# Two attentions and a mixture of experts: queries, keys and values projected with tokens stationary and turned afterwards, first expert weights and gathers issued in the last batch

**Profile.** How to read it: one execution, slowest core, us unless ns; L and a number is a source line. 1 busy time by engine, 2 the same in 40 slices (tenths; PEclk the granted TensorE clock), 3 DMA queues, 4 the chain that set the end, 5 groups by cost and what they waited for, 6 DMA issues and landing times. The chain is left out here.

```text
span 1654.8 us, 28021 instructions
## 1 busy us (share of the span) xinstructions
PE 1514.6 (92%) x10280; PEld 1207.1 (73%) x10280; DVE 881.2 (53%) x2146; ACT 609.4 (37%) x1248; POOL 485.1 (29%) x372
## 2 busy tenths in 40 slices
PE   3899999999998699999999999964899999999997
PEld 3566666666665577786877878854788888888886
DVE  5777677677671547546556365484333333333332
ACT  4044444444466234233333232220333333333432
POOL 4221221221200125234343351211233333333332
PEclk9889999999999799999999999977899999999999
DMA  4725335335420344424444332103852222222221
GB/s 126 135 56 98 81 62 104 82 68 85 90 34 15 132 142 134 120 91 124 116 143 122 95 101 57 14 13 116 287 145 39 38 35 39 39 39 35 38 39 27
DMA packets 96243, 138.84 MB, mean 84 GB/s; under 512 B 10880, under 2 KB 61824, under 8 KB 96112
## 3 DMA queue, kind: packets, MB, share of 16 engines
q1 hardware_dynamic: 76720, 106.89, 24.5%
q0 software_dynamic: 19392, 30.16, 9.9%
HBM read 79.18 MB, written 57.28 MB: 82 GB/s over the span
## 5 line engine op out<-in xcount | busy, mean ns | idle before, releaser
L1913 PE MATMUL ps<-W,xT 128*128 x1206 | 318.4, 399 | 8.6 <-DMA W<-w_scratch 8.3
L471 ACT ACTIVATE prob<-ps 128x512 f32<-128x512 f32 x320 | 188.1, 600 | 223.6 <-PE ps L402 219.1
L1913 PEld LDWEIGHTS ps<-W,xT 128*128 128x128 f32 x1206 | 213.9, 190 | 44.1 <-issue 9.4
L2009 DVE TENSOR_TENSOR h<-sl,ps 128x256 f32<-128x256 f32 x201 | 84.7, 421 | 284.0 <-ACT sl L1979 284.0
L1888 POOL DMA_INDIRECT out<-yo,qs x67 | 106.3, 1587 | 308.1 <-ACT yo L1991 287.6
L552 DVE CUSTOM_DVE_ANT_0 ps<-ps,causal 128x512 f32<-128x512 f32 (+1 forms) x256 | 157.1, 640 | 45.7 <-PE ps L370 44.3
L370 PE MATMUL ps<-kp,qs 128*128 128x512 f32 (+3 forms) x512 | 168.7, 378 | 8.5 <-DVE maxs L552 8.2
L1979 ACT ACTIVATE sl<-ps 128x256 f32<-128x256 f32 x201 | 77.5, 386 | 249.8 <-PE ps L1913 249.8
L370 PEld LDWEIGHTS ps<-kp,qs 128*128 128x128 f32 x512 | 90.8, 194 | 69.1 <-DVE maxs L552 33.4
L396 PE MATMUL ps<-qs,kp 128*128 128x512 f32 (+3 forms) x512 | 137.7, 334 | 1.4 <-DMA qs<-negT 1.4
L78 PE MATMUL ps<-W,hT 128*128 x402 | 129.6, 322 | 0.1
(11 more groups left out here) (263 smaller groups left out, 3464.1 us busy)
## 6 DMA issues: line engine op xcount, KB each, us to landing
W<-w_scratch SPq DMA_DIRECT2D x72, 256.0 KB, 5.9
qk_scratch<-qk SPq DMA_DIRECT2D x24, 512.0 KB, 2.8
qs<-qk_scratch SPq DMA_DIRECT2D x96, 128.0 KB
rt<-in_L_ffn_w SPq DMA_DIRECT2D x24, 384.0 KB, 4.5
w_scratch<-whi SPq DMA_DIRECT2D x24, 384.0 KB, 2.8
w_scratch<-wlo SPq DMA_DIRECT2D x24, 384.0 KB, 2.8
kp<-qk_scratch SPq DMA_DIRECT2D x96, 64.0 KB
x_sb<-in_L_attn_x POOLq DMA_DIRECT2D x8, 512.0 KB, 4.5
```

The costliest lines, as they stand in the source:

```text
L471: nc.scalar.activation(o, w, ACT.Exp, scale=HD ** -0.5).then_inc(exp_done, 1)
L1913: last = nc.tensor.matmul(ps[:, HB + s % 3, :], l, r, start=(n == 0), stop=(n == 5))
L2009: nc.vector.tensor_tensor(h32[s % 2], sl[s % 2], ps[:, HB + s % 3, 256:512], ALU.mult).then_inc(h_ready, 1)
```

**Starting point.**

| what | value |
|---|---|
| time, median of 3 runs | 1660.03 us (1655.04 to 1662.55) |
| profiled execution: its time / its span | 1656.6 us / 1654.8 us |
| busy in the span | PE 92%, PEld 73%, DVE 53%, ACT 37%, POOL 29% |
| mean granted clock of TensorE | 0.966 |
| stages, about | softmax attention 0 to 545 us, linear attention to 1138, experts to the end |
| GpSimd in 0 to 545 us, three operations of `pool_part` | 24 each, 1.28 us each |
| last operation of the routing / first gather issued | 1138.4 us / 1147.76 us |
| DMA share of the 16 engines, 1075 to 1120 us | 0.04 |

**Reference program.**

```python
xn  = layernorm(x)
x   = x + linear_attention(xn, Wq, Wk, Wv, proj, Wo, bo) + ffn(xn)

def ffn(x):                                    # the softmax attention, then the experts
    x = x + attention(rmsnorm(x, g1), wq, wk, wv, wo)
    return x + moe(rmsnorm(x, g2), gate, w1, w2, w3)

def attention(x, wq, wk, wv, wo):              # 16 query heads, 4 key/value heads of 16, causal
    q, k, v = x @ wq, x @ wk, x @ wv           # 256 x 256, 256 x 64, 256 x 64
    q = q * cos + rotate_half(q) * sin
    k = k * cos + rotate_half(k) * sin
    return softmax(q @ k.T / 4, causal) @ v @ wo

def moe(x, gate, w1, w2, w3):                  # 4 experts, the best 2 of each token, hidden size 768
    out = sum(weight_e * ((silu(x @ w1[e]) * (x @ w3[e])) @ w2[e]) for e in chosen)
```

**Modification.** Queries, keys and values come from one projection in which a tile of 128 tokens stands in TensorE and 384 weight columns stream past. VectorE multiplies by cos and by signed sin on the token rows (the halves of a head exchanged by two narrow operations) and copies v; GpSimd adds. TensorE then turns the rotated rows, ScalarE copies the high part and VectorE subtracts to get the low part. The rotated weights are gone. `front` keeps nine pieces and stands earlier and closer in the order. The experts' weights get one region that begins in the memory of the linear attention's weights; the first expert's weights are loaded and the first three gathers issued at the end of the linear attention's block, and the padding rows are filled near its beginning.

```diff
+CW = 512
+WEXP = 2 * (KT * NC + NC) * CW
+NX = 4
...
+def weight_blocks():
+
+
+    first = [(w13_at(h, kt, c), ((h * KT + kt) * NC + c) * CW) for h in range(2) for kt in range(KT) for c in range(NC)]
+    return first + [(w2_at(h, c), W2_AT + (h * NC + c) * CW) for h in range(2) for c in range(NC)]
...
+def gather_rows(pool, xt, xf_d, idx, i, gathered):
+
+    pool.indirect_dma_start(xt[i % NX], None, xf_d, bass.IndirectOffsetOnAxis(ap=idx[:, i:i + 1], axis=0)
+                            ).then_inc(gathered[i % NX], 16)
...
-        rc = sb("rc", [P, 3, S])
-        rs = sb("rs", [P, 3, S])
-        raw = rc[:, 0:KT, :]
+        rc = sb("rc", [P, NJ, WQK])
+        rs = sb("rs", [P, NJ, WQK])
+        qr = sb("qr", [P, NJ, WQK])
+        raw = rc[:].rearrange("p j c -> p (j c)")[:, 0:KT * (WQK + WV)].rearrange("p (k n) -> p k n", k=KT)
...
-            rows_at = (9, 10) if e is not None else (6, 7)
-            front_at = [rows_at[1] + 2 + (7 * n // 2 if e is not None else 3 * n) + k for n in range(NF) for k in range(2)]
+            rows_at = (7, 8) if e is not None else (6, 7)
+            front_at = [rows_at[1] + 2 + 3 * n + k for n in range(NF) for k in range(2)]
...
-                    sp.wait_ge(parts_ready, 3 * f + 1 + i)
-                    sp.dma_start(qk_v[1 - par][:, T, :, :], qk[:, :, T, :].bitcast(F32)).then_inc(parts_stored, 16)
+                    n = rows_of[T]
+                    sp.wait_ge(front_evac, NF * f + KT + NJ + 1 + i)
+                    sp.dma_start(qk_v[1 - par][0:n, T, :, :], qk[0:n, :, T, :].bitcast(F32)).then_inc(parts_stored, 16)
...
-                    elif n < 8:
-
-                        T, rot = T_ORDER[(n - 2) // 2], n % 2
-                        c = T * P + rot * D if T < 2 else WQ + rot * P
-                        w = [wA[i][:, k, c:c + P] for i in range(2)]
-                        last = mm3(nc, bank, w[0], w[1], xrT[0][:, k, :], xrT[1][:, k, :], k == 0, k == KT - 1)
+                    elif n < KT + NJ:
+
+                        j = n - KT
+                        l = [xrT[i][:, k, j * P:(j + 1) * P] for i in range(2)]
+                        w = [wA[i][:, k, :] for i in range(2)]
+                        last = mm3(nc, bank[:, 0:WQK + WV], l[0], l[1], w[0], w[1], k == 0, k == KT - 1)
                     else:
+                        T = T_ORDER[n - KT - NJ]
+                        if n == KT + NJ and not k:
+                            pe.wait_ge(roped, NJ * f + NJ)
                         for j in (2 * k, 2 * k + 1):
-                            for kt in range(KT):
-                                l = [xrT[i][:, kt, j * P:(j + 1) * P] for i in range(2)]
-                                w = [wA[i][:, kt, WQ + WK:] for i in range(2)]
-                                last = mm3(nc, bank[:, j * WV:(j + 1) * WV], l[0], l[1], w[0], w[1],
-                                           kt == 0, kt == KT - 1)
+                            last = nc.tensor.transpose(bank[0:rows_of[T], j * P:(j + 1) * P],
+                                                       qr[:, j, T * P:T * P + rows_of[T]], ident[:])
...
+                if what == "front" and n >= KT + NJ and k:
+                    T = T_ORDER[n - KT - NJ]
+                    r = rows_of[T]
+                    act.wait_ge(front_psum, NF * f + n + 1)
+                    if n == KT + NJ and not first(f):
+                        act.wait_ge(parts_stored, 16 * 3 * f)
+                    nc.scalar.copy(qk[0:r, 0, T, :], front_bank(e, n)[0:r, :]).then_inc(front_hi, 1)
...
-                    elif n < 8:
-                        T, rot = T_ORDER[(n - 2) // 2], n % 2
+                    elif n < KT + NJ:
+                        j = n - KT
                         dve.wait_ge(front_psum, NF * f + n + 1)
-                        if n == KT and not first(f):
-                            dve.wait_ge(parts_ready, 3 * f)
-                        nc.vector.tensor_tensor((rs if rot else rc)[:, T, :], bank, (sin if rot else cos)[:],
-                                                ALU.mult).then_inc(front_evac, 1)
+                        if j == 0 and not first(f):
+                            dve.wait_ge(roped, NJ * f)
+                        qkv = bank[:, 0:WQK].rearrange("p (h c) -> p h c", c=HD)
+                        turned = rs[:, j, :].rearrange("p (h c) -> p h c", c=HD)
+                        nc.vector.tensor_tensor(rc[:, j, :].rearrange("p (h c) -> p h c", c=HD), qkv,
+                                                cos[:, j, :].unsqueeze(1).broadcast_to([P, NH + NKV, HD]), ALU.mult)
+                        for c, o in ((0, 8), (8, 0)):
+                            nc.vector.tensor_tensor(turned[:, :, c:c + 8], qkv[:, :, o:o + 8],
+                                                    sin[:, j, c:c + 8].unsqueeze(1).broadcast_to([P, NH + NKV, 8]), ALU.mult)
+                        nc.vector.tensor_copy(vnew[:, j, :, :], bank[:, WQK:WQK + WV].rearrange("p (g c) -> p g c", c=HD)
+                                              ).then_inc(front_evac, 1)
                     else:
-                        dve.wait_ge(front_psum, NF * f + n + 1)
-                        nc.vector.tensor_copy(vnew[:], bank[:, 0:NJ * WV].rearrange("p (j g c) -> p j g c", j=NJ, c=HD)
-                                              ).then_inc(front_evac, 1)
+                        T = T_ORDER[n - KT - NJ]
+                        r = rows_of[T]
+                        dve.wait_ge(front_hi, NHI * f + n - NJ + 1)
+                        nc.vector.tensor_tensor(qk[0:r, 1, T, :], bank[0:r, :], qk[0:r, 0, T, :].bitcast(F32),
+                                                ALU.subtract).then_inc(front_evac, 1)
...
-                ins = nc.vector.tensor_scalar(raw[:, kt, 0:D + 2 * WV], raw[:, kt, 0:D + 2 * WV],
-                                              g1c[:, kt:kt + 1], None, ALU.mult)
+                ins = nc.vector.tensor_scalar(raw[:, kt, :], raw[:, kt, :], g1c[:, kt:kt + 1], None, ALU.mult)
...
+            nc.vector.tensor_copy(wA[0][:], raw)
...
+            nc.vector.tensor_tensor(wA[1][:], raw, wA[0][:].bitcast(F32), ALU.subtract)
...
-            parts_steps.start(f)
-            for i, T in enumerate(T_ORDER):
-                pool.wait_ge(front_evac, NF * f + 2 * i + 4)
-                if i == 0 and not first(f):
-                    pool.wait_ge(parts_stored, 16 * 3 * f)
-                parts_steps.link(pool, nc.gpsimd.tensor_tensor(qk[:, 0, T, :], rc[:, T, :], rs[:, T, :], ALU.add))
-                parts_steps.link(pool, nc.gpsimd.tensor_tensor(rc[:, T, :], rc[:, T, :], rs[:, T, :], ALU.add))
-                nc.gpsimd.tensor_tensor(qk[:, 1, T, :], rc[:, T, :], qk[:, 0, T, :].bitcast(F32),
-                                        ALU.subtract).then_inc(parts_ready, 1)
-            parts_steps.end()
+            for j in range(NJ):
+                pool.wait_ge(front_evac, NF * f + KT + j + 1)
+                if j == 0 and not first(f):
+                    pool.wait_ge(front_psum, NF * f)
+                nc.gpsimd.tensor_tensor(qr[:, j, :], rc[:, j, :], rs[:, j, :], ALU.add).then_inc(roped, 1)
...
+        w_at = nc.sbuf_base - 4 * WEXP
+        W = nc.alloc_sbuf_tensor_at("W", [P, NE * WEXP], F32R, offset=w_at)
...
+        def sync_ahead(sp):
+            sp.wait_ge(wh_stored, 16 * UNITS)
+            sp.wait_ge(wl_stored, 16 * UNITS)
+            for n, (to, at) in enumerate(weight_blocks()):
+                if n == 0:
+                    sp.wait_ge(ring_psum, NR * (B - 1) + KT + 16)
+                if to == w2_at(1, NC - 2):
+                    sp.wait_ge(ring_psum, NR * (B - 1) + KT + 16 + NP_)
+                sp.dma_start(W[:, to:to + CW].bitcast(F32), w_d[0, :, at:at + CW]).then_inc(w_in, 16)
...
+        def sync_pads(sp):
+            sp.wait_ge(zeros_ready, 2)
+            zero = KV[0][0:LD, :, LD:2 * LD].bitcast(F32)
+            for t in (xf_d, out):
+                sp.dma_start(t[NTOK:NTOK + P, :].rearrange("(a r) (q c) -> a (r q) c", r=2, c=LD), zero).then_inc(pad_stored, 16)
...
             sync_raw(sp, 0)
+            sync_pads(sp)
             sync_xf(sp, 0)
             program(sp, sync_part)
+            sync_ahead(sp)
...
             pool_z(pool, B - 1)
+            pool.wait_ge(xf_stored, 16 * B)
+            pool.wait_ge(pad_stored, 16 * 2)
+            pool.wait_ge(plan_ready, 1)
+            for i in range(NX - 1):
+                gather_rows(pool, xt, xf_d, idx, i, gathered)
...
-            sp.wait_ge(pad_zero, 1)
-            sp.dma_start(xf_d[NTOK:NTOK + P, :], xt[NX - 1]).then_inc(pad_stored, 16)
-            sp.dma_start(out[NTOK:NTOK + P, :], xt[NX - 1]).then_inc(pad_stored, 16)
-            sp.wait_ge(wh_stored, 16 * UNITS)
-            sp.wait_ge(wl_stored, 16 * UNITS)
-            for e in range(NE):
+            for e in range(1, NE):
...
-            nc.gpsimd.memset(xt[NX - 1], 0.0).then_inc(pad_zero, 1)
-            pool.wait_ge(xf_stored, 16 * B)
```

(104 more changed lines are left out.)

**After the run.** The edit saved 3.1% of the run time.

| | before | changed |
|---|---|---|
| median | 1661.12 us (4 runs, 1655.04 to 1662.55) | 1608.26 us (4 runs, 1602.10 to 1613.80) |
| ratio, 95% interval | | 0.9688 (0.9637 to 0.9738) |
| profiled execution: time / span | 1656.6 / 1654.8 us | 1612.61 / 1610.8 us |

Faster by 3.1%. First the changed kernel's page: the span and the busy shares of its engines.

What follows compares the result with a forecast made beforehand. TensorE was taken as the limit of the steady attention loop, busy 189.76 of 200 us. Gains of 26 (loop), 8 (prologue) and 14 (experts' start) sum to 48 us off 1660, about 1612 us; range 1594 to 1634 us.

Steps and rivals of the forecast that it cites:

- 5.6 us of TensorE a batch, 34 us in six, discounted to 26 because VectorE gets busier: Steady attention loop: fewer, narrower projection matmuls remove about 5.6 us of TensorE a batch, 34 us over six, counted as 26.
- The strongest way to the other side: Six attention batches: TensorE's queue stalls 9 us each behind longer VectorE and GpSimd evacuation, ending near 1666 us; slower 0.03.
- The wait of 8.37 us for the second batch's rows goes: Prologue: four short GpSimd additions replace nine ahead of the power, ending TensorE's wait; with simpler first weights, 8 us counted.
- 14 us at the start of the experts: Before the experts: early weights end the 8.31 us wait, gathers start some 9 us earlier, block change stays; 14 us.

Runs made afterwards that it cites:

- run 1648: The changed kernel with the projection's pieces at their old places in the order: profiled execution 1647.98 us, the time that 1648 us rounds.

**Why the prediction came out as it did.**

The main cause of the outcome is TensorE's time in the softmax attention. The projection with tokens stationary needs 24 matmuls of 384 columns and 12 transposes instead of 36 matmuls of 512 and 24 of 64, and in the pipelined batches TensorE is what a batch waits for: it gave up 5.35 us a batch and the batch became 4.82 us shorter, 28.0 us over the six batches that are projected beside other work. With 24 matmuls of 384 columns put back (4.2 us) the batches grew again by 4.21 us, to 60.57 us, though GpSimd's load stayed light and the order new. The second cause is the start of the experts, 13.3 us. Against the kernel before, the new softmax attention alone measured 0.9771 of its time, the early start of the experts alone 0.9906, and both 0.9688.

Point by point:

- *5.6 us of TensorE a batch, 34 us in six, discounted to 26 because VectorE gets busier.* The size was right, the discount too large: 28.0 us came. VectorE rose by only 0.8 us a batch (2.6 had been forecast). In the steady batches 0.53 us of TensorE's 5.35 was lost, about as much as its short waits for the rotated rows (1.7 us in three batches).
- *The strongest way to the other side: TensorE's in-order queue stalls behind the longer chain, 9 us in each of six batches, about 1666 us.* It did not come, but such a stall is real, and it is the place in the order that keeps it away; the prediction did not speak of the places. With the projection's pieces at their old places the batches took 61.9 to 62.8 us, more than before the change, and the run 1648 us. What stalled was not the evacuation itself: the second of three turned parts was ready 11.1 us later in the batch, went to DRAM and back too late, and TensorE waited 26.6 us in six waits for the stacks, and its clock fell in such gaps (0.95 over three batches, 1.00 with the new places). The new places in the kernel before changed a batch by 0.25 us. Neither the thin projection nor the places give the 28 us alone.
- *The wait of 8.37 us for the second batch's rows goes, since GpSimd's nine additions no longer stand ahead of the power; 8 us in the prologue.* This step failed. The wait is still 7.92 us. Already before, the additions were not what the power stood behind: GpSimd had been idle for 0.30 us when VectorE's statistics released it (row below). The additions only slowed two small operations of these statistics (0.58 and 1.09 us instead of 0.17 and 0.16). Now VectorE reaches the second batch's statistics only after the last turned part of the first. What was won lies ahead of the wait: the first weights, without rotated copies, were ready on VectorE at 14.2 instead of 19.0 us, and the first projection began 3.98 us earlier (16.25 instead of 20.23). TensorE's first scores started 7.55 us earlier (50.72 instead of 58.27 us), but most of the maxima after them ran at half clock and took 30.70 us instead of 27.58. So the negation of the first batch's maxima came 4.43 us earlier: about half of the 8.
- *14 us at the start of the experts, from weights and gathers issued early, the block change staying.* 13.26 us measured. But the two gains were not alike: with the weights and padding rows early and the gathers late 10.1 us were won, and the gathers' 8 us of head start was worth 3.2, because TensorE then waits for the change of blocks, which the gathers themselves delay by 1.75 us.

So the total was near (1612 forecast, 1608.26 measured) with an overcounted prologue (8 against 4.4) and an undercounted steady loop (26 against 28.0), and that these two errors largely cancel is luck. The profiles differ by 44.0 us against 52.9 us between the medians; that is within what single runs of either kernel scatter (1655.04 to 1662.55 and 1602.10 to 1613.80 us), so how near the total came says little of the steps.

The power of the second batch on GpSimd in the kernel before, for the third point:

```profile
37.72 1.65 POOL L636 TENSOR_TENSOR inv<-vin,mhalf 128x8 f32<-128x8 f32 x1 [0.30 <-DVE vin L511]
```

The lower clock in the first maxima shows in the view of windows (length, then busy us of PE, PEld, DVE, ACT, POOL with their instructions, TensorE's clock, DMA share, GB/s). Before, at full clock, with VectorE as the limit:

```profile
62.00:80.00 18.00, 15.22 (x56) 8.33 (x56) 18.00 (x58) 0.00 (x0) 0.71 (x1) 1.00 0.60 95
```

changed, at half clock (1.2 of 2.4 GHz), with TensorE as the limit:

```profile
56.00:74.00 18.00, 18.00 (x53) 11.45 (x51) 17.52 (x53) 0.00 (x0) 0.00 (x0) 0.50 0.71 134
```

In TensorE's timeline a head pair's scores took 3.22 us (from 61.30 to 64.52 us) and take 3.52 (from 58.25 to 61.77), 2.1 us over the seven pairs behind the first; the first pair took 0.96 us longer, with a wait of 1.42 us for VectorE's maxima in it. Ahead of it TensorE had stood still for 2.20 and 0.95 us at the turning. Why the clock fell there stays open. With the projection's matmuls doubled it fell as well. With the projection's pieces at their old places it fell too, but was back at full from 64 us; the pairs then took 3.1 to 3.3 us, and the first maxima 28.83 us.

**What to carry to other kernels.**

Where one engine's in-order queue is the limit of a software pipeline, work taken off it shortens the period nearly as much (here 4.82 us for 5.35), as long as the results that the next period needs are ready in time; a cheaper form with a longer chain of engines must start earlier in the order, and both had to be changed together here. At the change from one block of code to the next, loads of the first data can be hidden under the last work of the block before, but the change itself stays, and issues put ahead of it on the engine that reaches it last delayed it here (1.75 us for three gathers).

**What the runs showed of the hardware.**

Two small VectorE operations were held until a GpSimd operation beside them ended. In the prologue of the kernel before, VectorE's timeline has

```profile
36.35 1.09 DVE L510 TENSOR_TENSOR vt<-vt,mv 128x4 f32<-128x4 f32 x1
```

beside GpSimd's

```profile
36.15 1.26 POOL L648 TENSOR_TENSOR qk<-rc,qk 128x512 fp32r<-128x512 f32 x1
```

and both end at 37.4 us; a smaller one ahead of it took 0.58 us and ended at 36.10, where the GpSimd operation beside it ended at 36.07. In the changed kernel GpSimd has nothing to do there:

```profile
32.20 0.16 DVE L547 TENSOR_TENSOR vt<-vt,mv 128x4 f32<-128x4 f32 x1
```

0.16 us instead of 1.09 for 4 elements a partition. The trace agrees with the Trainium skill, SBUF — State Buffer, section Terms (shared port pair), which describes a pair of ports that VectorE and GpSimd compete for and that one of them holds alone for a whole instruction, while the other is blocked.

The change between two blocks took 7.1 us in the kernel before, from the start of GpSimd's last store to its first operation in the next block (1137.30 to 1144.40 us), and the profile shows no engine at work between 1138.6 and 1144.4 us.
